# A second norm that only takes off the mean, a first norm in four groups, and six shared tiles behind the pairs

### What does this kernel compute?

```python
x = x + xattn(layernorm(x), token_ids, ctx)
x = x + ffn(layernorm(x), router_w, e_bias, w_up, w_down, shared_up, shared_down)

# xattn: E = 4, each expert's Wg = Wu = Wd = ctx[e] (256 x 256)
expert = minimum(token_id // 3125, 3)
y[e] = (silu(h @ ctx[e].T) * (h @ ctx[e].T)) @ ctx[e].T

# ffn: 16 experts with an inner width of 128, shared expert of 512
scores = sigmoid(h @ router_w.T)
s = scores + e_bias                 # 4 groups; the best 2 by their top-2 sums stay
i1, i2 = top_2(s, in those groups)
w = scores[i] / (sum of both + 1e-20)
routed = sum over i of w * (relu(h @ w_up[i]) ** 2) @ w_down[i]
shared = (relu(h @ shared_up) ** 2) @ shared_down
```

### Which lines change?

The second norm only takes the mean off the rows. `centre` aggregates the statistics of one tile on VectorE as soon as its pairs are added, GpSimd subtracts the mean, and each tile is transposed, routed and written to the table by itself, between the last five pairs. The factor 1/std is computed once for all tiles and is multiplied onto the logits; its square goes onto the shared tiles as they are added and onto the weights of the two experts. The first norm is taken in four groups (1, 2, 3 and 2 tiles) instead of three. The weights of the pairs of the first layer have six buffers, three of which later serve the second layer; the 2 MB transfers of `w_up` and `w_down` are issued by GpSimd between its subtractions, not right after the gathers of X. The constants are built in another order and waited for in parts. Two shared down tiles instead of four stand before the pairs, six behind them, and the row numbers are inverted before the last up block.

The diff is cut to its core; ScalarE's list follows TensorE's order in the same way.

```diff
-LN1_GROUPS = [(0, 2), (2, 5), (5, NT)]
-LN2_GROUPS = [(0, CT), (CT, NT)]
-NW1, NW2 = 4, 6
-SD_EARLY = 4
+LN1_GROUPS = [(0, 1), (1, 3), (3, 6), (6, NT)]
+NW1, NW2 = 6, 6
+SD_EARLY = 2
...
-        W2 = sb("W2", [P, NW2, KB * F2])
+        W2 = W1[:, 0:NW2 // 2, :].rearrange("p n (h w) -> p (n h) w", h=2)
...
-            for c, (t0, t1) in enumerate(LN2_GROUPS):
-                for t in range(t0, t1):
-                    sp.wait_ge(normed2[t], 1)
-                sp.dma_start(table_t[:, t0:t1, :], XN[:, t0:t1, :]).then_inc(table_out, 16)
+            for t in range(NT):
+                sp.wait_ge(centred, t + 1)
+                sp.dma_start(table_t[:, t, :], XN[:, t, :]).then_inc(table_out, 16)
...
-            const(pool.memset(ident[:], 0.0))
-            const(pool.memset(same_token[:], 1.0))
-            const(pool.memset(lower_group[:], 1.0))
-            count(lane[:], [[1, P]])
-            count(expert_no[:], [[1, E2]])
-            count(parts1[:, :, 0], [[0, NT]], channel=NT)
-            count(parts1[:, :, 1], [[1, NT]])
             pool.wait_ge(consts, n[0])
             const(pool.memset(same_row[:, :, 0], 0.0))
+            assert n[0] == CONSTS_COUNT
             const(pool.affine_select(out=before[:], in_=before[:], compare_op=ALU.is_gt, fill=0.0, base=0,
                                      pattern=[[1, P]], channel_multiplier=-1))
             const(pool.affine_select(out=upto[:], in_=upto[:], compare_op=ALU.is_ge, fill=0.0, base=0,
                                      pattern=[[-1, P]], channel_multiplier=1))
+            assert n[0] == CONSTS_BASE
+            count(expert_no[:], [[1, E2]])
+            count(parts1[:, :, 0], [[0, NT]], channel=NT)
+            count(parts1[:, :, 1], [[1, NT]])
+            count(lane[:], [[1, P]])
+            assert n[0] == CONSTS_PLACE
...
@@ -324,15 +329,22 @@
                     X[:, t * D:(t + 1) * D], None, x_rows,
                     bass.IndirectOffsetOnAxis(ap=token_of[:, t:t + 1], axis=0),
                     bounds_check=TOKENS - 1, oob_is_err=False).then_inc(x_in[t], 16)
-            pool.dma_start(WU[:].rearrange("p (e k f) -> p e k f", e=E2, k=KB),
-                           w_up.rearrange("e (k p) f -> p e k f", p=P)).then_inc(wu_in, 16)
-            pool.dma_start(WD[:].rearrange("p (e d) -> p e d", e=E2),
-                           w_down.rearrange("e p d -> p e d")).then_inc(wd_in, 16)
             pool.wait_ge(scaled1, len(LN1_GROUPS))
             for q in range(4):
                 pool.memset(Y[:, q * NR * D // 4:(q + 1) * NR * D // 4], 0.0).then_inc(y_zero, 1)
-
-            pool.wait_ge(table_out, 16 * len(LN2_GROUPS))
+            pool.wait_ge(xt_moved, NT)
+            for t in range(NT):
+                pool.wait_ge(mean_ready, t + 1)
+                pool.tensor_scalar(XN[:, t, :], X[:, t * D:(t + 1) * D], mv[:, t, 0:1], None, ALU.subtract
+                                   ).then_inc(centred, 1)
+                if t == 0:
+                    pool.dma_start(WU[:].rearrange("p (e k f) -> p e k f", e=E2, k=KB),
+                                   w_up.rearrange("e (k p) f -> p e k f", p=P)).then_inc(wu_in, 16)
+                if t == 2:
+                    pool.dma_start(WD[:].rearrange("p (e d) -> p e d", e=E2),
+                                   w_down.rearrange("e p d -> p e d")).then_inc(wd_in, 16)
+
+            pool.wait_ge(table_out, 16 * NT)
             pool.wait_ge(rows_ready, 1)
             for r in range(NR):
                 pool.indirect_dma_start(
...
             def transpose_w(e):
+                pe.wait_ge(consts, CONSTS)
...
@@ -434,18 +447,14 @@
                                      W1[:, n % NW1, b * F1:(b + 1) * F1], start=(b == 0), stop=(b == 1))
                 last.then_inc(y_ready, 1)
 
-            def route(c):
-                t0, t1 = LN2_GROUPS[c]
-                pe.wait_ge(rw_saved, 1)
-                if c:
-                    pe.wait_ge(scored, c)
-                else:
+            def route(t):
+                if t == 0:
+                    pe.wait_ge(rw_saved, 1)
                     pe.wait_ge(pairs1_ready, 2)
-                for t in range(t0, t1):
-                    pe.wait_ge(xt_saved, NT + t + 1)
-                    for kb in range(KB):
-                        last = pe.matmul(LOGITS[:, t * E2:(t + 1) * E2], XT2[:, kb, t * P:(t + 1) * P], RT[:, kb, :],
-                                         start=(kb == 0), stop=(kb == KB - 1))
+                pe.wait_ge(xt_saved, NT + t + 1)
+                for kb in range(KB):
+                    last = pe.matmul(LOGITS[:, t * E2:(t + 1) * E2], XT2[:, kb, t * P:(t + 1) * P], RT[:, kb, :],
+                                     start=(kb == 0), stop=(kb == KB - 1))
                 last.then_inc(logits_ready, 1)
 
             def shared_up_block(m):
...
             transpose_x1(0)
+            hidden(0, e[0])
             transpose_x1(1)
-            hidden(0, e[0])
+            transpose_x1(2)
             hidden(1, e[1])
             project(0)
-            for t in range(*LN1_GROUPS[1]):
-                transpose_x1(t)
             hidden(2, e[2])
             project(1)
+            for t in range(*LN1_GROUPS[2]):
+                transpose_x1(t)
             hidden(3, e[3])
             project(2)
             hidden(4, e[4])
             project(3)
-            for t in range(*LN1_GROUPS[2]):
+            hidden(5, e[5])
+            project(4)
+            for t in range(*LN1_GROUPS[3]):
                 transpose_x1(t)
-            for n in range(5, NP1):
+            for n in range(6, NP1):
                 hidden(n, e[n])
                 project(n - 1)
+                transpose_x2(n - 6)
+                if n > 6:
+                    route(n - 7)
             project(NP1 - 1)
-            for t in range(*LN2_GROUPS[0]):
+            for t in range(5, NT):
                 transpose_x2(t)
-            route(0)
-            shared_up_block(0)
-            for t in range(*LN2_GROUPS[1]):
-                transpose_x2(t)
-            route(1)
-            for m in range(1, 5):
+                route(t - 1)
+            route(NT - 1)
+            for m in range(5):
                 shared_up_block(m)
             rank_rows()
-            for m in range(5, 2 * SB):
-                shared_up_block(m)
+            shared_up_block(5)
+            shared_up_block(6)
+            invert_rows()
+            shared_up_block(7)
             shared_down_tile(0)
-            invert_rows()
-            shared_down_tile(1)
             pe.wait_ge(wd_in, 16)
             pe.wait_ge(pairs2_ready, 1)
-            e = pair_experts(mybir.EngineType.PE, e_reg2, 0, NP2, NR - 1, E2 - 1)
-            for t in range(2, SD_EARLY):
-                shared_down_tile(t)
+            e = pair_experts(mybir.EngineType.PE, e_reg2, 0, 12, NR - 1, E2 - 1)
+            shared_down_tile(1)
...
-            def score(c):
-                t0, t1 = LN2_GROUPS[c]
-                act.wait_ge(logits_ready, c + 1)
-                nc.scalar.activation(SC[:, t0:t1, :], LOGITS[:, t0 * E2:t1 * E2].rearrange("p (t e) -> p t e", e=E2),
-                                     ACT.Sigmoid).then_inc(scored, 1)
+            def score():
+                act.wait_ge(logits_scaled, 1)
+                nc.scalar.activation(SC[:], scaled_logits[:], ACT.Sigmoid).then_inc(scored, 1)
...
+            for n in range(6, NP1):
                 gate(n)
-            act.wait_ge(xt_moved, NT)
-            for t in range(2):
-                apply_norm(0, t, normed2, scaled2)
-            for t in range(*LN2_GROUPS[0]):
+                save_xt2(n - 6)
+            for t in range(5, NT):
                 save_xt2(t)
-            score(0)
-            for t in range(CT, CT + 2):
-                apply_norm(1, t, normed2, scaled2)
-            for t in range(*LN2_GROUPS[1]):
-                save_xt2(t)
-            score(1)
+            score()
...
-                dve.wait_ge(consts, CONSTS)
+                dve.wait_ge(consts, CONSTS_COUNT)
...
+                dve.wait_ge(consts, CONSTS_PLACE)
...
+            def centre(t):
+                settle()
+                V.bn_aggr(mv[:, t, :], stats[:, t, :]).then_inc(mean_ready, 1)
+
+            def scale_logits():
+                dve.wait_ge(logits_ready, NT)
+                V.tensor_tensor(scaled_logits[:], LOGITS.rearrange("p (t e) -> p t e", e=E2),
+                                rstd[:].unsqueeze(2).broadcast_to([P, NT, E2]), ALU.mult).then_inc(logits_scaled, 1)
+                then(V.tensor_tensor(rstd_squared[:], rstd[:], rstd[:], ALU.mult))
...
-                V.tensor_tensor(X[:, t * D:(t + 1) * D], YB[use % 2][:, 0:D], X[:, t * D:(t + 1) * D], ALU.add
-                                ).then_inc(y_free, 1)
+                V.scalar_tensor_tensor(out=X[:, t * D:(t + 1) * D], in0=YB[use % 2][:, 0:D],
+                                       scalar=rstd_squared[:, t:t + 1], in1=X[:, t * D:(t + 1) * D],
```

(162 more changed lines are left out.)

1 line of the change is left out of this document (added).

### What does the profiler show before the change?

The page is one execution under the profiler, slowest core; times in us unless marked ns, Lnnn a source line. Parts: engine busy times, 40 slices in busy tenths (PEclk is TensorE's granted clock), DMA queues, the critical chain, the costliest instruction groups (busy, mean ns, idle before and its releaser), DMA issues.

```text
span 149.8 us, 2417 instructions
## 1 busy us (share of the span) xinstructions
PE 104.7 (70%) x579; PEld 81.1 (54%) x579; DVE 84.0 (56%) x297; ACT 47.5 (32%) x121; POOL 58.1 (39%) x83
## 2 busy tenths in 40 slices
PE   0660198839999599999952999999999999400000
PEld 0550184736897377454642778898888868200000
DVE  0852976523377980888387116666778752238600
ACT  3230138344333445775600035556222200000000
POOL 7047790071000000000047777700077777407760
PEclk9999999987999999999997589999999999955555
DMA  3868549999430044000006737744356322289320
GB/s 87 278 212 287 195 89 281 293 353 360 167 139 1 2 147 140 0 0 0 0 20 189 211 112 193 217 156 146 138 202 231 134 98 95 86 249 352 117 98 24
DMA packets 13804, 22.85 MB, mean 153 GB/s; under 512 B 2000, under 2 KB 8544, under 8 KB 13792
## 3 DMA queue, kind: packets, MB, share of 16 engines
q1 hardware_dynamic: 10432, 12.22, 24.1%
q0 software_dynamic: 3360, 10.49, 22.8%
HBM read 11.56 MB, written 4.19 MB: 105 GB/s over the span
## 4 chain that ended last, share of the span: by engine, by line
PE 52%; DVE 14%; DMA 12%; POOL 7%; issue 7%; ACT 2%; POOLq 1%; SPq 1%; DVEq 0%; ACTq 0%
PE Y L514 10%; PE H L506 9%; PE H L458 9%; PE H L422 6%; PE Y L469 6%; DMA W<-WT 5%; PE T L388 5%; PE Y L433 4%; POOL routed L344 3%; DMA XS<-routed 3%; DMA X<-in_x,token_of 2%; PE M L447 2%; POOL out L349 2%; DVE X L990 2%; DMA routed<-Y,dest 2%
## 5 line engine op out<-in xcount | busy, mean ns | idle before, releaser
L338 POOL DMA_INDIRECT XS<-table,source x16 | 16.1, 1005 | 46.7 <-DVE source L892 42.1
L344 POOL DMA_INDIRECT routed<-Y,dest x16 | 15.8, 987 | 16.2 <-DVE Y L906 12.9
L469 PE MATMUL Y<-sd,GS 128*128 128x256 f32 x64 | 17.5, 436 | 4.3 <-DVE X L816 4.3
L514 PE MATMUL Y<-WD,AT 128*128 (+1 forms) x62 | 19.5, 396 | 0.4 <-DVE AT L899 0.3
L506 PE MATMUL H<-XST,W 128*128 (+1 forms) x124 | 19.4, 279 | 0.3 <-issue 0.3
L469 PEld LDWEIGHTS Y<-sd,GS 128*128 128x128 f32 x64 | 13.9, 222 | 7.7 <-issue 5.5
L506 PEld LDWEIGHTS H<-XST,W 128*128 128x128 f32 x124 | 16.5, 191 | 2.8 <-issue 1.5
L906 DVE SCALAR_TENSOR_TENSOR Y<-Y,mask 128x256 f32 (+1 forms) x31 | 15.0, 484 | 5.0 <-PE Y L514 2.2
L422 PE MATMUL H<-XT,W 128*128 (+1 forms) x88 | 14.1, 315 | 3.0 <-DMA W<-WT 2.8
L422 PEld LDWEIGHTS H<-XT,W 128*128 128x128 f32 x88 | 13.1, 224 | 4.9 <-issue 4.7
L458 PE MATMUL H<-XT,su 128*128 128x512 f32 x32 | 14.5, 600 | 0.0
(11 more groups left out here) (146 smaller groups left out, 144.5 us busy)
## 6 DMA issues: line engine op xcount, KB each, us to landing
W<-WU SPq DMA_DIRECT2D x31, 128.0 KB
W<-WT SPq DMA_DIRECT2D x11, 256.0 KB, 3.6
WU<-in_L_ffn_w_up POOLq DMA_DIRECT2D x1, 2048.0 KB, 11.8
WD<-in_L_ffn_w_down POOLq DMA_DIRECT2D x1, 2048.0 KB, 18.2
XS<-routed SPq DMA_DIRECT2D x8, 256.0 KB, 4.6
ctx_raw<-in_ctx SPq DMA_DIRECT2D x2, 512.0 KB, 4.2
table<-XN SPq DMA_DIRECT2D x2, 512.0 KB, 3.1
su<-in_L_ffn_shared_up SPq DMA_DIRECT2D x1, 512.0 KB, 6.3
```

What stands on the lines that cost most here:

```text
L338: pool.indirect_dma_start(XS[:, r, :], None, table, bass.IndirectOffsetOnAxis(ap=source[:, r:r + 1], axis=0), bounds_check=TOKENS - 1, oob ...
L344: pool.indirect_dma_start(routed, bass.IndirectOffsetOnAxis(ap=dest[:, r:r + 1], axis=0), Y[:, r * D:(r + 1) * D], None, bounds_check=ROWS ...
L469: last = pe.matmul(YB[use % 2][:, 0:D], GS[:, c * SB + ib, j * P:(j + 1) * P], sd[:, ib, :], start=(ib == 0), stop=(ib == SB - 1))
L514: pe.matmul(YB[use % 2][:, 0:D], AT[:, n % 2, :], WD[:, bass.ds(e * D, D)], start=True, stop=True).then_inc(y_ready, 1)
```

### How fast was the old version?

| what | before |
|---|---|
| time, median of 3 runs | 153.43 us |
| lowest and highest | 151.6 and 179.34 us |
| profiled execution: its time, its span | 151.54 us, 149.8 us |
| granted TensorE clock, mean | 0.904 |
| busy PE, DVE, ACT, POOL | 104.7, 84.0, 47.5, 58.1 us |
| first pair begins on PE | 19.30 us |
| first shared up block begins | 54.86 us |
| inverted row numbers read by DVE | 75.22 us |
| rows of the first slots transposed | 87.81 us |
| one shared down tile at full clock | 1.73 us |
| 31 pairs and what lies between them | 88.5 to 121.0 us |
| last scatter issued, read back begins | 128.16, 131.44 us |

### Did it help?

Faster: a run takes 5.0% less time than it did.

The changed kernel takes 145.17 us (median of 4 runs, 143.83 to 146.13) against 152.82 us before: ratio 0.9495, 95% interval 0.9357 to 0.9633, so 7.65 us less by the medians. One slow execution of each kernel, 179.34 us before and 146.13 us after, is left out of the ratio. The changed kernel's profiled execution took 144.58 us with a span of 142.8 us, 7.0 us under the span of before.

What follows compares the result with a forecast made beforehand. TensorE was taken to bound the kernel up to the last pair wherever it isn't made to wait. 6 us there and 5 us in the routing made 11 us off 151.54: 140.5 us, range 136.5 to 146.5.

Steps and rivals of the forecast that it cites:

- Fewer shared tiles ahead of the slots: Routing, row inversion to first slot: 13.3 us falls to 6 to 6.5 us, 7 less.
- Inverting the row numbers earlier: Routing: one up block and one down tile, some 3.5 us, fill the wait after the inversion; no separate gain given.
- 2 us back: Slots: 16 gathers at 1005 ns and their issue come later than slots of 1.1 us want them, losing 2 us.
- The rival of slots at a low clock: Slots waiting for gathers and weights stay near clock 0.60: 0.9 us more each for 16, near 155 us; slower 0.02.
- The wait for weights in the first layer: First expert layer: TensorE idles 3.4 us behind an 8.16 us weight load; six buffers and later transfers remove it.
- the gap behind it: First layer, stretch after the weight wait, at granted clock 0.89: fed without a gap it wins about 1 us.
- The early first pair: First layer's start: first norm of one tile and split constants bring TensorE's first pair forward by an estimated 2 us.
- The 1.4 us set aside for new small waits: Up to the last pair: new waits on the norm chains and GpSimd's centring take back 1.4 of 7.4 us.
- The second norm: Around the second norm: half of TensorE's 1.9 us idle time goes; transposes and logits moved into the pairs win nothing.
- The end: Behind the pairs: six tiles of 1.75 us fit narrowly beside the stores and the read back; the end is unchanged.

### Why was the prediction right, and which of its terms were not?

The forecast was 140.5 us with a range of 136.5 to 146.5; 145.17 lies in it, and the direction is right. But 11 us were forecast and 7.65 came (7.0 in the spans). The main cause of the gain is the order of the routing stage. With that order (fewer shared tiles ahead of the slots, and the row numbers inverted earlier) undone in the changed kernel it took 151.23 us, 6.1 more than 145.17; put alone into the kernel before, it brought 153.40 down to 148.83, with an interval of the ratio, 0.9373 to 1.0021, that just includes no change, and with the first slot 4.9 us earlier in the trace. The main cause of the shortfall is the first norm in four groups: with three groups again the changed kernel took 142.05 us, 3.1 less, which is 11.35 under the 153.40 of the kernel before in the same session, close to the 11 forecast. That the time of the change as it stands lies in the range is partly luck: 2.3 us of the gain come from a term that the forecast had at nothing (the earlier inversion, below), and without them the time would be near 147.5, an estimate from 145.17 + 2.3, outside the range.

**Fewer shared tiles ahead of the slots: right.** The forecast took the two shared tiles at half clock (6.53 us) and the idle wait for the experts' numbers off the path and expected the stretch from the row numbers to the first slot to fall from 13.3 to 6 or 6.5 us. It fell to 7.42, so 5.9 us were won instead of 7, and the granted clock stayed at 1.00 through it where it had been 0.60 during those tiles.

**Inverting the row numbers earlier: left out of the sum.** TensorE now inverts them before the last up block and the first down tile, which together take some 3.5 us. From the first up block to the row numbers it is 14.7 us, against 75.22 - 58.19 = 17.0 before and 17.2 with the order undone: 2.3 us that the forecast didn't count. (The run with the order undone has the shared tiles moved back as well.) It had the move only as work that fills a later wait.

**"2 us back" for the gathers: the wrong cause.** No wait for a gather shows in the changed kernel. Something else took more: the slots, from the first up product to the last add, took 114.62 - 77.34 = 37.3 us against 122.33 - 88.55 = 33.8 before, 3.5 us back. With the up products of two slots done, TensorE stood 2.1 us while VectorE read 31 experts' numbers into registers (2.56 us of the chain), a cost that had been hidden behind the shared tiles now gone, and the next products ran slower, at a granted clock of 0.60 from 80 to 84 us. Of the 3.5 us, 2.0 are added idle time of TensorE in these slots (2.4 against 0.4 us) and 1.5 added busy time (34.9 against 33.4 us). The same wait, 2.3 us, appears with the new order alone. With the reads moved behind two squares the time was 143.45 us (142.64 to 146.19, against 143.83 to 146.13), but the trace shows the stop again one square later, and of a lead of 1.8 us only 0.65 at the end, 0.7 of it gone in a wait for a gather. So the gathers are near to being a limit, but not yet the one that acts here; what a real removal of the reads brings is open.

**The rival of slots at a low clock: didn't come.** The forecast feared slots that keep a clock near 0.60, 0.9 us more for each of 16, and a time near 155 us. The granted clock was 0.95 from the first slot to the last add. The price doesn't follow from its own rows either: a slot of 1.1 us takes 1.1 / 0.60 = 1.8 us at that clock, 0.7 more, and 16 of them would end near 152 us.

**The wait for weights in the first layer: gone, but worth less.** The forecast gave it 3.4 us. The wait itself was 2.8 us before. It vanished, yet with four buffers and the early 4 MB transfers back the kernel took 146.53 us, only 1.4 more, which the ranges (144.24 to 148.96 against 143.83 to 146.13) don't tell from nothing; the trace of that run has the seventh pair 1.3 us later. That worth is measured beside the four norm groups, which leave TensorE idle in the same place. With three groups and the new transfers the first six pairs took 16.05 us, against 19.98 before: 3.9 less, near the 3.4 and 1 forecast for the load and the gap behind it. No run has the old transfers beside three groups.

**The early first pair, 2 us for a first norm of one tile and split constants: the step that failed.** The first pair did begin 2.9 us earlier, at 16.38 us. But the step took the start for the stage. The six pairs behind it need all the tiles, and the tiles got a fourth chain of small dependent operations on VectorE (2.7 us for one tile, from its statistics at 12.01 to its factor at 14.70 us; 3.0 for the next two, from 15.82 to 18.87) and a chain cut open by an add: VectorE waited 3.36 us for the first pair's result with the norm of tiles 3 to 5 half done. At the seventh pair 0.55 us of the lead were left. With three groups the first pair began at 18.59 and the seventh at 34.64 us. So the norm of one tile brought the first pair forward by 2.2 of those 2.9 us, and the six pairs behind it took 22.35 us, not 16.05. That run changed the number of groups and the order of VectorE's adds together; which of them cost more is open. The 1.4 us set aside for new small waits were meant for this, and for GpSimd, and far too small.

**The clock: a smaller part of it.** In the changed kernel the granted clock was 0.50, that is 1.2 GHz, from 14 to 26 us; it fell while TensorE stood idle for 5.9 us ahead of the first tile, and TensorE had short gaps between its products afterwards. With 30 extra products in that idle stretch and in one gap behind it the second pair's eight up products took 1.15 us, not 2.07, and the seventh pair began 1.25 us earlier, but the kernel took 145.14 us, the same: in its trace the clock fell around the up blocks, to 0.69 from 52 to 56 us. The page "TensorE: Matmul & The Clock Gate" of the Trainium skill, Part 1, states that TensorE's clock is gated to half when it has been idle; the rows agree after this idle stretch. The kernel before was recorded at 1.00 behind 7.9 us of idling, but its first sixteen up products took 3.39 us there, where sixteen take some 2.1 in its later pairs, so its matmuls were slow at first as well, and only the recorded clock disagrees.

**The second norm: the idle time as expected, the busy time not.** From the seventh pair to the up blocks it is 16.5 us against 18.9 before, 2.4 us won. The forecast had half of 1.9 us of idle time go, and TensorE's idle time fell from 1.9 to 1.1 us. It gave the transposes and logits nothing, yet TensorE's busy time fell by 1.6 us. Before, transposes and logits were a block of their own behind the pairs; now TensorE is busy for 15.41 of the 16.47 us and waits 0.9 us for GpSimd. No run isolates this part or shows why the busy time fell. GpSimd's subtraction takes 930 ns a tile where VectorE's normalisation takes 408; "Trainium Architecture — The Big Picture" of the Trainium skill, in its table of the five engines, puts GpSimd's streaming elementwise work at half VectorE's speed, and here it is 2.3 times slower, off the path for all but the last tiles.

**The end: nearly unchanged, as forecast.** From the last add to the end of the span it is 28.2 us against 27.5. The six shared tiles fit beside the stores and the read back.

By the spans the sum is: 3.0 us up to the first up block (6 forecast), 2.3 for the inversion (0), 5.9 up to the first slot (7), 3.5 lost in the slots (2), 0.7 lost at the end (0), together 7.0. The measured worths of the parts (6.1, 1.4 and -3.1 us) don't add up to 7.65 and needn't, since an idle stretch of one part can hide another's.

### What carries over to other kernels?

A stage that must see all its tiles is not begun earlier by starting its first tile earlier: follow the tile that the fourth or fifth step needs, and look for operations that wait for another engine in the middle of a chain that this engine is waiting for. Before work is moved off the critical path, list what was hidden behind it, register reads too; they come to light next. Independent matmuls are best spent where TensorE would wait for a long chain elsewhere, and only as many as fill it.

### What was not expected of the hardware?

The granted clock of a stretch and the speed of its matmuls need not agree. In the changed kernel the first pair's eight up products (the eight matmuls of 128x128x128 of `hidden`) ran at a recorded clock of 0.50; in the run with the late register reads the same eight ran at a recorded 1.00, and took the same time. The changed kernel, TensorE's busy time, granted clock, DMA share and GB/s from 14 to 18 us, and its timeline there:

```profile
14.00:18.00 4.00, 2.31 (x9) 0.50 0.90 321
```

```profile
16.38 2.05 PE L435 MATMUL H<-XT,W 128*128 128x128 f32 x8 [0.52 <-issue]
```

And the same two views of the run with the late reads:

```profile
14.00:18.00 4.00, 2.74 (x10) 1.00 0.90 322
```

```profile
15.64 2.05 PE L435 MATMUL H<-XT,W 128*128 128x128 f32 x8 [0.52 <-issue]
```

In the steady pairs eight such products take 1.05 to 1.15 us. The kernel before was recorded at 1.00 too while its first sixteen products ran slow.

```profile
19.30 3.39 PE L422 MATMUL H<-XT,W 128*128 128x128 f32 x16
```

Here the duration of the matmuls was the safer sign of a slow TensorE; the page "TensorE: Matmul & The Clock Gate" of the Trainium skill warns in Part 1 that the recorded events of this throttle have been unreliable, which fits. And reading numbers into an engine's registers is not free: 31 of them took VectorE's queue 2.72 us in the changed kernel (2.87 with the reads moved, 2.98 with the order undone) and 11 took 1.74, so the time doesn't simply follow their number.
